# Mixing stage: the six one-hot tiles of a sample pair added on GpSimd, and one count and rank product on TensorE in place of six

### Which function is being tuned?

```python
h = _L0_tok_ref(x, ...)                       # (64, 256, 64) windowed attention over images
h = jnp.concatenate([h, _L0_txt_ref(...)], 1) # (64, 384, 64): 64 samples of 384 tokens
h = h + _L0_attn_ref(_layernorm(h), ...)      # linear attention, 16 heads, gelu
# mixture of experts: 16 experts, the best two of each token
x = _layernorm(h)
logits = jnp.einsum('bsd,de->bse', x, gate_w) + gate_b
probs = jax.nn.softmax(logits, axis=-1)
top_probs, top_idx = jax.lax.top_k(probs, 2)
top_probs = top_probs / jnp.sum(top_probs, axis=-1, keepdims=True)
dispatch = jnp.sum(one_hot(top_idx, 16) * top_probs[..., None], axis=-2)
h1 = einsum('bsd,edh->bseh', x, w1); h2 = einsum('bsd,edh->bseh', x, w2)
expert_out = einsum('bseh,eho->bseo', silu(h1) * h2, w3)
return h + einsum('bseo,bse->bso', expert_out, dispatch)
```

### What does the change do?

GpSimd gets three additions at the start of its step, before the first three scatters: tiles 0 to 2 plus tiles 3 to 5 of the pair's one-hot tiles (128 x 360), and from that two more (128 x 120 each) that leave the sum of all six in `hot_sum`. TensorE's count waits for that sum (f_summed) and is one product in place of six, and so are each of the two rank products one step later. The additions wait for e_hot (the one-hot tiles, written one step earlier), and the second waits for g_front of the pair two before. `hot` itself is still read by VectorE as before.

```diff
--- before.py
+++ after.py
@@ -1087,6 +1087,7 @@
         same, same_before = sb("same", [P, R, R]), sb("same_before", [P, R, R])
         before = sb("before", [P, 4, R])
         hot = sb("hot", [P, 4, R, DUOS], FP16)
+        hot_three, hot_sum = sb("hot_three", [P, R // 2, DUOS], FP16), sb("hot_sum", [P, 2, DUOS], FP16)
         gap_exp, one_more, inverse, share = (sb(x, [P, R]) for x in ("gap_exp", "one_more", "inverse", "share"))
         parts = sb("gate_parts", [P, 2, R])
         place_no = sb("place_no", [P, 2, R])
...
@@ -1173,12 +1174,10 @@
                         mm(p_cent2[:, 0:TOK], K("center"), mixed[:, (u - 4) % 2, :], start=True, stop=True).then_inc(s["d_cent"], 1)
                     if on[6]:
 
-                        pe.wait_ge(s["e_hot"], f + 1)
+                        pe.wait_ge(s["f_summed"], f + 1)
                         read("e_at", e + 1)
                         read("g_address", g)
-                        for r in range(R):
-                            last = mm(p_second[0:DUOS, 0:1], hot[:, (u - 6) % 4, r, :], H16("ones16")[:, 0:1], start=(r == 0), stop=(r == R - 1))
-                        last.then_inc(s["f_count"], 1)
+                        mm(p_second[0:DUOS, 0:1], hot_sum[:, u % 2, :], H16("ones16")[:, 0:1], start=True, stop=True).then_inc(s["f_count"], 1)
                     if on[2]:
 
                         pe.wait_ge(s["b_n"], c1 + 1)
@@ -1196,14 +1195,12 @@
 
                         read("f_over", f + 1)
                         read("e_at", e + 1)
-                        for r in range(R):
-                            mm(p_second[:, 0:DUOS], H16("before16"), hot[:, (u - 7) % 4, r, :], start=(r == 0), stop=False)
+                        mm(p_second[:, 0:DUOS], H16("before16"), hot_sum[:, (u - 1) % 2, :], start=True, stop=False)
                         mm(p_second[:, 0:DUOS], end[0:DUOS, (u - 7) % 4:(u - 7) % 4 + 1].broadcast_to([DUOS, P]), K("ident")[0:DUOS, 0:DUOS],
                            start=False, stop=True)
                         read("a_log", a + 1)
                         read("c_hcopy", c1)
-                        for r in range(R):
-                            mm(p_third[:, 0:DUOS], H16("before16"), hot[:, (u - 7) % 4, r, :], start=(r == 0), stop=False)
+                        mm(p_third[:, 0:DUOS], H16("before16"), hot_sum[:, (u - 1) % 2, :], start=True, stop=False)
                         mm(p_third[:, 0:DUOS], room[0:DUOS, (u - 7) % 4:(u - 7) % 4 + 1].broadcast_to([DUOS, P]), K("ident")[0:DUOS, 0:DUOS],
                            start=False, stop=True).then_inc(s["g_front"], 1)
                     if on[4]:
@@ -1529,6 +1526,15 @@
                             G.indirect_dma_start(out=n.pages, out_offset=bass.IndirectOffsetOnAxis(ap=place_i[:, (u - 8) % 4, r:r + 1], axis=0),
                                                  in_=rows[:, (u - 8) % RING, r, :], in_offset=None).then_inc(sent[(u - 8) % RING], 16)
 
+                    if on[6]:
+                        pool.wait_ge(s["e_hot"], f + 1)
+                        wait(pool, s["f_summed"], f)
+                        G.tensor_tensor(hot_three[:, :, :], hot[:, (u - 6) % 4, 0:3, :], hot[:, (u - 6) % 4, 3:6, :], ALU.add).then_inc(s["f_three"], 1)
+                        pool.wait_ge(s["f_three"], f + 1)
+                        wait(pool, s["g_front"], f - 1)
+                        G.tensor_tensor(hot_sum[:, u % 2, :], hot_three[:, 0, :], hot_three[:, 1, :], ALU.add).then_inc(s["f_two"], 1)
+                        pool.wait_ge(s["f_two"], f + 1)
+                        G.tensor_tensor(hot_sum[:, u % 2, :], hot_sum[:, u % 2, :], hot_three[:, 2, :], ALU.add).then_inc(s["f_summed"], 1)
                     if on[8]:
                         pool.wait_ge(s["g_place"], h + 1)
                         pool.wait_ge(s["f_meta"], h + 1)
```

More of the change, by code:

```diff
@@ L1109, in mixing @@
                  "d_hcopy d_hi d_lo e_go e_top e_at e_gap e_order e_twice e_duo e_same e_hot e_same_before e_before e_code "
-                 "f_exp f_more f_inverse f_share f_parts f_meta f_meta_no f_start f_count f_over f_asked f_asked1 f_fresh f_page f_shift "
+                 "f_three f_two f_summed f_exp f_more f_inverse f_share f_parts f_meta f_meta_no f_start f_count f_over f_asked f_asked1 f_fresh f_page f_shift "
                  "f_wrapped f_end f_edge f_edge1 f_edge2 f_limit f_state "
```

### Where does the old version spend its time?

The page is one execution under the profiler, slowest core; times in us unless marked ns, Lnnn a source line. Parts: engine busy times, 40 slices in busy tenths (PEclk is TensorE's granted clock), DMA queues, the critical chain, the costliest instruction groups (busy, mean ns, idle before and its releaser), DMA issues. The chain is left out here.

```text
span 2016.9 us, 42253 instructions
## 1 busy us (share of the span) xinstructions
PE 1680.1 (83%) x12394; PEld 1007.3 (50%) x12395; DVE 1493.2 (74%) x4270; ACT 1120.3 (56%) x1836; POOL 1061.1 (53%) x1228
## 2 busy tenths in 40 slices
PE   4888748899899899899578988888872899999997
PEld 2555522222222222222156766666751778888886
DVE  5999937989888998898537777767772556666664
ACT  2888845556556555655366666656651344444443
POOL 0000036656656656655003666656666477777776
PEclk9888879999999999999789999999985999999999
DMA  7555711322222322221200000000001322222221
GB/s 166 133 130 128 216 42 42 126 85 97 111 83 83 125 83 97 111 83 43 42 1 5 30 28 30 27 25 29 28 31 35 65 65 61 67 70 71 68 61 31
DMA packets 117622, 143.92 MB, mean 71 GB/s; under 512 B 16462, under 2 KB 103361, under 8 KB 113296
## 3 DMA queue, kind: packets, MB, share of 16 engines
q1 hardware_dynamic: 101136, 123.34, 21.6%
q0 software_dynamic: 16384, 19.37, 3.0%
HBM read 101.69 MB, written 45.09 MB: 73 GB/s over the span
## 5 line engine op out<-in xcount | busy, mean ns | idle before, releaser
L1784 POOL DMA_INDIRECT out_h<-y,x_rows x320 | 315.0, 984 | 140.7 <-issue 93.3
L1013 POOL TENSOR_TENSOR tree<-xs 128x1024 f32<-128x1024 f32 x64 | 155.4, 2428 | 255.0 <-POOLq L75 252.5
L1729 ACT ACTIVATE act<-p_h 128x512 f32<-128x512 f32 x160 | 95.6, 597 | 249.9 <-PE p_h L1687 249.9
L1529 POOL DMA_INDIRECT pages<-rows,place_i x192 | 194.9, 1015 | 67.6 <-issue 67.3
L1761 DVE SCALAR_TENSOR_TENSOR hid<-p_h,x_rows,act 128x128 f32<-128x128 f32 x640 | 180.2, 344 | 37.2 <-ACT act L1729 31.9
L1711 PE MATMUL p_y<-w,hid_t 128*128 x1280 | 177.0, 279 | 20.8 <-issue 19.4
L741 PE MATMUL p_kv<-xs,wk 64*64 64x512 f32 x1024 | 153.0, 668 | 48.4 <-DVE qk L952 48.3
L937 DVE TENSOR_TENSOR w_wide<-p_kv,w_wide 128x1024 f32<-128x1024 f32 x128 | 155.8, 1221 | 37.5 <-ACT w_wide L866 25.6
L1687 PE MATMUL p_h<-w,xt 128*128 x1280 | 169.9, 274 | 12.5 <-DVE hid L1761 9.4
L952 DVE TENSOR_TENSOR qk<-p_kv,qs 128x1024 f32<-128x1024 f32 x128 | 153.3, 1217 | 34.4 <-PE p_kv L741 34.4
L1711 PEld LDWEIGHTS p_y<-w,hid_t 128*128 128x128 f32 x1280 | 155.5, 190 | 38.9 <-issue 38.6
(11 more groups left out here) (288 smaller groups left out, 4079.7 us busy)
## 6 DMA issues: line engine op xcount, KB each, us to landing
xs<-in_x SPq DMA_DIRECT2D x32, 2048.0 KB, 8.1
pages<-pad SPq DMA_DIRECT2D x16, 1320.0 KB, 9.2
x_rows<-pages SPq DMA_DIRECT2D x160, 132.0 KB
out_h<-y,x_rows POOLq DMA_INDIRECT x320, 2.1
ids<-in_ids SPq DMA_DIRECT2D x16, 256.0 KB, 5.4
pos<-in_pos SPq DMA_DIRECT2D x16, 256.0 KB, 3.4
pages<-rows,place_i POOLq DMA_INDIRECT x192, 2.3
raw<-in_w SPq DMA_DIRECT2D x4, 512.0 KB, 8.3
```

Source lines behind the costliest of these rows:

```text
L1013: G.tensor_tensor(tree1[:, :].rearrange("p (y rowx) -> p y rowx", rowx=128), halves[:, rows, 0, :], halves[:, rows, 1, :], ALU.add).then_i ...
L1529: G.indirect_dma_start(out=n.pages, out_offset=bass.IndirectOffsetOnAxis(ap=place_i[:, (u - 8) % 4, r:r + 1], axis=0), in_=rows[:, (u - 8) ...
L1784: nc.gpsimd.indirect_dma_start(out=out_rows, out_offset=bass.IndirectOffsetOnAxis(ap=rows[:, uo, j, ROW_NO:ROW_NO + 1], axis=0), in_=y[:, ...
```

### What were the times without the change?

| | before |
|---|---|
| median of 3 runs | 2021.02 us |
| the profiled execution's own time | 2019.63 us |
| its span | 2016.9 us |
| TensorE busy in the span | 1680.1 us (83%) |
| VectorE busy | 1493.2 us (74%) |
| ScalarE busy | 1120.3 us (56%) |
| GpSimd busy | 1061.1 us (53%) |
| mean granted TensorE clock | 0.932 |

### Faster or slower?

The edit cost 2.5% of the run time.

The changed kernel takes 2068.15 us (median of 4 runs, 2065.44 to 2084.29) against 2020.8 us before. The ratio of the mean times is 1.0251, 95% interval 1.0197 to 1.0305: it is slower, by 2.0 to 3.1%. The profiled execution took 2065.44 us with a span of 2063.6 us, 46.7 us more than before. All of that lies in the mixing stage. From the end of `page_room` of the first pair, the last operation of GpSimd's list chain, to that of the last, 32 pairs and thus 31 steps, it takes 501.6 us after and 454.0 us before, 47.6 us more (before, from 1088.2 to 1542.2 us of the span, so the stage reaches further than the 1040 to 1520 us given above); what lies ahead is 1.8 us longer, what follows 2.8 us shorter.

A forecast was written before the change was run, and what follows sets the result against it. The prediction took a ring of waits through all engines to bound the mixing stage. To 2020.8 us it added 32 x 1.3 = 42 us and about 2 us in the drain: 2064 us, range 2044 to 2084 us.

The forecast's parts named there:

- a ring of waits: Mixing stage: no engine is full; waits running through all engines set the step, and TensorE idles for the gelu.
- the delay: Mixing stage: attention sums start 1.3 us late behind GpSimd's additions, not absorbed but back in each of 32 steps.
- three handovers: Between GpSimd's dependent additions and on to TensorE's count: about 0.2 us each, within 2.3 us for the additions.
- The drain: End of the mixing stage, where less other work covers GpSimd: about 2 us more.
- the fifteen: TensorE's removed products, five counting and ten ranking, beside waits in the mixing stage: credited with 0 to 0.1 us a step.
- 42 + 2 us: Mixing stage: 32 steps of 1.3 us delay make 42 us, plus about 2 us in the drain.
- first term: Mixing stage: the late attention sums, 1.3 us in each of 32 steps, 42 us.
- The strongest way to the other side: GpSimd's FP16 sum is there before the gelu ends; 0.3 us less ranking a step gives 2011 us; chance of faster 0.03.

### Why was the prediction right, and where its parts were not?

The main cause of the slower time is the wait that the change puts on a ring: TensorE's count now waits for GpSimd's third addition, and that makes each full step of the mixing stage about 1.0 us longer, 26 of the 47.6 us that the stage lost. The rest is 13 us for a fall of TensorE's clock in ten steps and 9.6 us in the last six. The stage is counted here in 31 steps, from the end of `page_room`, the last operation of GpSimd's list chain, to the next; the last six are the drain, in which no new pairs come in. A slow step is one in which TensorE's granted clock falls to 0.50 for a part.

**What bounds the stage.** I had said that a ring of waits sets the step, that TensorE idles for the gelu after its count, and that fewer count products free nothing there. Right: with the three additions kept on GpSimd but the counts and ranks made from six tiles each, the first 25 steps took 374.6 us, against 376.0 us before and 414.0 us after the change.

**The main cause.** I had said that the additions stand behind GpSimd's list chain, that the count must await them, and that the delay recurs in each step. Right, and this is the main cause: the count now waits for the third addition (TensorE stood idle for it for 54.2 us in the stage), and in a usual step the way from `wrapped` through the chain to the attention sums takes 5.19 us where it took 4.16 us, while the rest of the ring stays at 10.67 us. With the ranks made from six tiles again and the count left as one product that waits for the sum, the first 25 steps took 402.4 us, 26.4 us more than before.

**Its size.** I had 1.3 us a step in 32 steps, 42 us; it measured 1.03 us in a full step. The additions were sized at 2.3 us with three handovers, plus 0.35 us to the attention sums, 2.66 us from the end of the chain. In the step read from the profile it measured 2.36 us (1257.74 to 1260.10 us): the first addition starts without a handover, the 128 x 360 addition takes 0.86 us where I had 0.94 us, and the attention sums start 0.10 us after the single product. It would have been less still, but the third addition takes 0.81 us where the second, of the same shape, takes 0.41 us: it starts together with VectorE's addition of the gelu.

**The drain.** I had about 2 us for it. That step failed: the last six steps grew by 9.6 us. In the kernel before GpSimd is the limit in most of them (13.0 us of its own work a step, with no wait for another engine), so whatever is added to it is added to the step: 1.0 us in the usual one of the changed kernel (14.0 us), and 1.7 us with the additions kept and everything on TensorE as before, where the last six took 89.2 us against 78.0 us. One step of the changed kernel's drain lost 3.9 us; the clock was down for part of it, and GpSimd waited 2.09 us for the page shift. I had read only one step in the middle of the stage and let it stand for all.

**The removed products.** I had credited the fifteen with 0 to 0.1 us a step. That they are worth nothing in a step at full clock was right: from the attention sums to the second variance product it takes 4.62 us after (1260.10 to 1264.72 us) and 4.63 us before (1251.43 to 1256.06 us), and part of their time became idle time ahead of that product. The product before, then after:

```profile
1256.06 0.88 PE L1214 MATMUL mix<-sq,f 128*128 128x384 f32 x2 [0.34 <-issue]
...
1264.72 0.88 PE L1211 MATMUL mix<-sq,f 128*128 128x384 f32 x2 [0.60 <-issue]
```

That their going could cost time had no term in the sum, and there the forecast was wrong. Without them the clock falls to 1.2 GHz for part of ten of the first 25 steps and each loses 1.3 us, 13 us in all. With the ranks alone made from six tiles again, one step was slow, and the 25 steps took 11.6 us less. With the count alone made from six tiles again, and each rank still one product, seven steps were slow, where none was with both restored.

**The sum.** 42 + 2 us had been forecast. The parts measured 26 + 13 + 9.6 us, about 49 us by these rounded terms, against 47.6 us in the stage. The time of 2068.15 us lies close to the 2064 us forecast, but that is in part luck, because an oversized first term covered for two that were too small or missing. The strongest way to the other side, in which the sum is there before the gelu ends, didn't come about: it came 0.97 us after.

**What stays open.** Why just ten steps fell and not others was not settled. Nor was it why ten products of 256 columns, put into TensorE's idle time before the count, left nine slow steps, where the ten of the ranks left one. Each count of slow steps is that of one profiled execution; the whole time with the ranks put back (2061.41 us) isn't clear of that of the changed kernel, though the mean granted clock was higher in all four of its executions (0.923 to 0.927 against 0.911 to 0.920). Nor was it settled why the mixing stage begins up to 11.5 us later in the changed and edited kernels than in the one before.

### What carries over to other kernels?

Work that is taken from an engine just ahead of a longer wait was worth nothing here, and the new hand-over that it needed was paid in each step, because the helper's result stood on a ring of waits. Look at what the helper does just before, and count from there to the consumer; what goes beyond the wait that the consumer had anyway is what the step loses. Read the fill and the drain of a pipeline apart from its middle, as another engine can be the limit there. And on TensorE a removal isn't free of risk: in this step, with its many small waits, fewer products cost clock.

### What did the runs show of the hardware that had not been expected?

- Ten FP16 products, 0.52 us of TensorE's busy time in a step of 15.8 us (six of them in a row take 0.48 us where one takes 0.22 us), decided in the profiles whether the granted clock stayed at 1.00. With the count waiting for the sum there were ten slow steps of 25 without them and one with them; with the count made from the six tiles, seven without and none with. 1.25 us of products elsewhere in the step, ahead of the count, left nine.
- A GpSimd addition of 128 x 360 in FP16 takes 0.86 us and one of 128 x 120 takes 0.41 us, so 1.9 ns a column in FP16 against 2.24 ns in FP32. The Trainium skill's page "GPSIMD Engine Reference", section "Elementwise — side-by-side cycle accounting", states about 2.6 cycles an element for a two-input operation in FP32; at the 1.2 GHz of its specifications that is an estimate of 2.2 ns, and the FP32 rows here agree.
- The same 128 x 120 addition takes 0.41 us, or mostly 0.7 to 0.83 us and at most 1.06 us (median 0.74 us in the changed kernel for the third addition, 0.41 us for the second). In the changed kernel 25 of the 64 such additions took over 0.5 us, and all 25 ran beside VectorE's addition of the gelu, whose two inputs lie in SBUF. Of the 39 short ones one ran beside it for more than 0.1 us, and two beside VectorE products with an input in PSUM. The same page, section "Specifications", states that GpSimd's SBUF interfaces are shared with VectorE and that there is contention with VectorE instructions that have two SBUF inputs. The rows fit it, and moving the additions ahead of the list chain brought the third one's median to 0.41 us; no run here took the VectorE addition away.
- A gap of mostly 0.65 us stood between the end of GpSimd's list chain and its first scatter, and the scatter behind it took 1.10 or 1.60 us. With the three additions in between, the gap ahead of the scatter was mostly 0.17 to 0.43 us. With TensorE's work left as before, that is how about 2.0 us of new work fitted into steps in which GpSimd had idled for 1.5 us.
